# Lookup-table work moved one place later in a perceiver kernel

### What is the reference?

```python
x = x + _L0_xattn_ref(_layernorm(x), ctx_2048, ...)   # fp8-like cross attention, loop over 8 batches
x = x + _L0_attn_ref(_layernorm(x), ...)              # state-space layer
x = x + _L0_ffn_ref(_layernorm(x), Wr, Wg, Wu, Wd)    # 8 experts, the best 2 of each token
x = x + _L1_xattn_ref(_layernorm(x), ctx_2048, mask)  # "read" stage: masked attention over the context
x = x + _L1_attn_ref(_layernorm(x), Wq, Wk, Wv, Wo)   # rotary attention
x = x + _L1_ffn_ref(_layernorm(x), lut, gate_idx, up_idx, down_idx)

def _L1_ffn_ref(x, lut, gate_idx, up_idx, down_idx):
    def _ghost_linear(x, idx, lut):
        w = lut[idx]
        return jnp.einsum('bsh,oh->bso', x, w)
    gate = _ghost_linear(x, gate_idx, lut)
    up = _ghost_linear(x, up_idx, lut)
    h = jax.nn.silu(gate) * up
    return _ghost_linear(h, down_idx, lut)
```

### Which lines change?

In step 4 only two pieces are made in place of three, and the third goes to step 5, which passes one on in turn, and so on. Step 7 then has one term (5, 2) where it had (6, 0), and the place behind the loop (6, 0) where it had (6, 1). In the expert stage the leaves follow the silus of items 2, 3 and 5 in place of 2, 3 and 4. The last piece (7, 2) is made in the read stage: its leaf behind the first exponentials, its term behind `read_weights(0)`, its DMA issue behind the statistics of k = 3. The mask conversion on GpSimd now stands behind the issue of (6, 2) as well as of (6, 1).

```diff
 (loop_act, step)
-                if b:
-                    for m in range(3):
-                        leaf(act, b - 1, m)
+                for place in LUT_TERMS[b]:
+                    leaf(act, *place)
+                if b == 7:
+                    leaf(act, LUT_STEPS, 0)
+                    leaf(act, LUT_STEPS, 1)
...
         LUT_STEPS = 6
+        LUT_TERMS = {b: [(b - 1, m) for m in range(3)] for b in range(1, 4)}
+        LUT_TERMS[0] = []
+        LUT_TERMS[4] = [(3, 0), (3, 1)]
+        LUT_TERMS[5] = [(3, 2), (4, 0), (4, 1)]
+        LUT_TERMS[6] = [(4, 2), (5, 0), (5, 1)]
+        LUT_TERMS[7] = [(5, 2)]
...
 (loop_dve, step)
-                term(dve, b - 1, 0)
+                term(dve, *LUT_TERMS[b][0])
                 shift(b, k)
...
-                term(dve, b - 1, 1)
+                term(dve, *LUT_TERMS[b][1])
...
-                term(dve, b - 1, 2)
+                for place in LUT_TERMS[b][2:]:
+                    term(dve, *place)
...
             shift(7, 1)
-            term(dve, LUT_STEPS, 0)
+            term(dve, LUT_STEPS - 1, 2)
             sums(7, 1)
...
-            term(dve, LUT_STEPS, 1)
+            term(dve, LUT_STEPS, 0)
             for hf in range(2):
                 read_values(3, hf)
...
 (tail_act)
                 silu(n)
                 if n + 2 < NE - 2:
                     hi_of_experts(n + 2)
-                if 2 <= n <= 4:
-                    leaf(act, LUTN // 2 - 1, n - 2)
...
+                if n == 2:
+                    leaf(act, LUT_STEPS, 2)
+                elif n == 3:
+                    leaf(act, LUT_STEPS + 1, 0)
+                elif n == 5:
+                    leaf(act, LUT_STEPS + 1, 1)
...
             read_exponentials(0)
+            leaf(act, LUT_STEPS + 1, 2)
             copy_probs(0)
...
 (tail_pool)
-            add_terms(pool, LUT_STEPS, range(2))
+            add_terms(pool, LUT_STEPS, range(1))
...
-            add_terms(pool, LUT_STEPS, range(2, 3))
+            add_terms(pool, LUT_STEPS, range(1, 3))
...
-            add_terms(pool, LUT_STEPS + 1)
+            add_terms(pool, LUT_STEPS + 1, range(2))
             for k in (3, 4, 5):
                 for j in range(TT):
                     deviations_of(2 * k + 3 + j, slice(j, j + 1))
+                if k == 3:
+                    add_terms(pool, LUT_STEPS + 1, range(2, 3))
...
 (tail_dve)
                 add_expert(n - 1)
-                if n == 2:
-                    term(dve, LUT_STEPS, 2)
+                if n < 4:
+                    term(dve, LUT_STEPS, n - 1)
                 elif n < 6:
-                    term(dve, LUT_STEPS + 1, n - 3)
+                    term(dve, LUT_STEPS + 1, n - 4)
...
             read_weights(0)
+            term(dve, LUT_STEPS + 1, 2)
             add_read(0)
```

### Where does the old version spend its time?

The page is one execution under the profiler, slowest core; times in us unless marked ns, Lnnn a source line. Parts: engine busy times, 40 slices in busy tenths (PEclk is TensorE's granted clock), DMA queues, the critical chain, the costliest instruction groups (busy, mean ns, idle before and its releaser), DMA issues.

```text
span 424.7 us, 6862 instructions
## 1 busy us (share of the span) xinstructions
PE 413.5 (97%) x2424; PEld 292.0 (69%) x2430; DVE 346.8 (82%) x698; ACT 249.1 (59%) x781; POOL 35.8 (8%) x58
## 2 busy tenths in 40 slices
PE   8999999999999999999999999999999999999897
PEld 3454455788885757678676686785496799837496
DVE  5989999987999799689899998978887697746821
ACT  3477898688647778748986578564505263220220
POOL 0010000030000001001001000110010014101000
DMA  8699110501002015993555835698337979730000
GB/s 265 236 187 407 45 59 2 199 2 48 4 2 99 1 51 123 223 297 76 123 124 102 200 68 100 156 199 348 74 79 270 389 250 244 145 125 2 2 2 25
DMA packets 14591, 56.80 MB, mean 134 GB/s; under 512 B 1824, under 2 KB 2912, under 8 KB 13280
## 3 DMA queue, kind: packets, MB, share of 16 engines
q1 hardware_dynamic: 11104, 39.31, 25.3%
q0 software_dynamic: 3456, 17.11, 21.4%
HBM read 41.40 MB, written 0.26 MB: 98 GB/s over the span
## 4 chain that ended last, share of the span: by engine, by line
PE 77%; DVE 10%; issue 6%; ACT 3%; DMA 3%; POOL 0%; ACTq 0%; DVEq 0%; POOLq 0%
PE PS L482 11%; PE PS L1820 10%; PE PS L453 9%; PE PS L455 9%; PE PS L454 9%; PE PS L1849 3%; PE PS L535 3%; PE PS L1287 3%; DMA lutw_dt.float<-luttmp_dt.float 2%; PE PS L1835 2%; PE PS L492 1%; PE PS L1153 1%; PE PS L1295 1%; PE PS L1135 1%; PE PS L374 1%
## 5 line engine op out<-in xcount | busy, mean ns | idle before, releaser
L605 ACT ACTIVATE sq_dt.float<-PS 128x128 bf16<-128x128 f32 x256 | 67.0, 278 | 26.9 <-PE PS L455 20.4
L482 PE MATMUL PS<-s_dt.float,ctx_ring_dt.float 128*128 128x512 f32 x128 | 57.8, 593 | 0.0
L605 ACT ACTIVATION_READ_ACCUMULATOR sq_dt.float<-PS 128x1 f32 x256 | 53.6, 209 | 0.0
L453 PE MATMUL PS<-wkc_dt.float32r,ctx_hi_dt.float32r 128*128 128x512 f32 x128 | 51.5, 402 | 0.2
L455 PE MATMUL PS<-wkc_dt.float32r,ctxT_ring_dt.float32r 128*128 128x512 f32 x128 | 50.0, 390 | 0.0
L454 PE MATMUL PS<-wkT_dt.float32r,ctx_hi_dt.float32r 128*128 128x512 f32 x128 | 49.9, 390 | 0.0
L687 ACT ACTIVATE luttmp_dt.float<-low_bit_dt.float,vec_dt.float,small_dt.float 128x1536 f32<-128x1536 uint8 x24 | 38.5, 1654 | 8.5 <-DMA lutw_dt.float<-luttmp_dt.float 8.5
L1820 PE MATMUL PS<-wch_dt.float,xs_dt.float 128*128 128x512 f32 x96 | 42.0, 592 | 0.0
L482 PEld LDWEIGHTS PS<-s_dt.float,ctx_ring_dt.float 128*128 128x128 f32 x128 | 23.6, 190 | 23.6 <-issue 23.0
L700 POOL DMA_DIRECT2D lutw_dt.float<-luttmp_dt.float x21 | 18.2, 868 | 234.5 <-DVE luttmp_dt.float L694 234.5
L694 DVE SCALAR_TENSOR_TENSOR luttmp_dt.float<-idx_dt.float,luttmp_dt.float 128x1536 f32<-128x1536 uint8 x21 | 36.5, 1752 | 0.0
(11 more groups left out here) (305 smaller groups left out, 849.5 us busy)
## 6 DMA issues: line engine op xcount, KB each, us to landing
lutw_dt.float<-luttmp_dt.float POOLq DMA_DIRECT2D x21, 768.0 KB, 6.1
wch_dt.float<-in_chunks SPq DMA_DIRECT2D x5, 1024.0 KB, 8.1
ctxT_ring_dt.float<-in_ctxT SPq DMA_DIRECT2D x8, 512.0 KB, 3.4
ctx_ring_dt.float<-in_ctx SPq DMA_DIRECT2D x8, 512.0 KB, 3.5
keysT_dt.float<-in_ctxT SPq DMA_DIRECT2D x8, 512.0 KB, 6.9
keys_dt.float<-in_ctx SPq DMA_DIRECT2D x8, 512.0 KB, 7.3
zu_dt.float<-in_wproj SPq DMA_DIRECT2D x1, 2048.0 KB, 7.3
A_first_dt.float<-in_wproj SPq DMA_DIRECT2D x1, 2048.0 KB, 8.1
```

The costliest lines, as they stand in the source:

```text
L453: nc.tensor.matmul(o, x_hi, hi[:, c, :], start=c == 0, stop=False)
L482: last = nc.tensor.matmul(mix_bank(b, c), keysr[k][:, t, c * 128:c * 128 + 128], sS[k][:, t, :], start=t == 0, stop=t == KT - 1)
L605: last = nc.scalar.activation(sq[:, (4 * hf + g) * D:(4 * hf + g + 1) * D], key_bank(b, 2 * t + hf)[:, g * D:(g + 1) * D], ACT.Square, acc ...
```

### How long did it take before?

| | before |
|---|---|
| median of 3 runs | 426.92 us (426.8 to 428.3) |
| profiled execution, its own time | 426.5 us |
| its span | 424.7 us |
| granted TensorE clock | 1.0 |
| TensorE busy | 413.5 us (97%) |
| VectorE busy | 346.8 us (82%) |
| ScalarE busy | 249.1 us (59%) |
| GpSimd busy | 35.8 us (8%) |
| 24 leaves on ScalarE (L687) | 38.5 us, 1654 ns each |
| 21 terms on VectorE (L694), 128x1536 f32 | 36.5 us, 1752 ns each |
| 21 accumulating DMAs (L700) | 868 ns each on GpSimd, 6.1 us to landing |

### Faster or slower?

Change in run time: -0.41%.

The changed kernel took 425.73 us in the median of 15 runs (424.76 to 427.19), the kernel before 427.16 us beside it. The medians lie 1.43 us apart. The ratio is 0.9959, 95% interval 0.9946 to 0.9972: about 1.75 us less (1.2 to 2.3), and clear of the measurement's noise. (One run of before at 471.81 us is left out of the ratio.)

What follows compares the result with a forecast made beforehand. The prediction took TensorE to bound the kernel where the change acts, so only its holes counted. Closing two, with the read stage at cost 0, gave 426.92 - 0.54 - 0.60 = 425.8 us, range 424.8 to 427.1.

Steps and rivals of the forecast that it cites:

- TensorE sets the end where the change acts, and only its holes count: 196 to 290 us: TensorE works 35.47 of 36.00 us, then without a hole; moved work counts only where TensorE waited.
- The hole at step 5 is VectorE's, behind two terms of 3.42 us; without one it closes: Start of step 5: TensorE idle 0.54 us for VectorE's late first score read-out; one term fewer closes it, -0.54 us.
- VectorE would arrive some 1.7 us earlier: Start of step 5: without one of two terms, VectorE reaches its first score read-out some 1.7 us earlier.
- In the expert stage a leaf that waited 6.52 us for an adding DMA held up the silu of item 5; behind that silu it does no harm: Expert stage, leaf at 359.00: TensorE lost 0.60 us before the down product at 361.92; the hole closes, -0.60 us.
- The moved leaf ends near 360.7 us and the next silu can bear it: Expert stage: the leaf behind item 5's silu waits to about 359, ends near 360.7, ahead of the need for item 6's silu.
- The last piece costs nothing in the read stage: Read stage: idle 2.09 us on ScalarE for a 1.65 leaf, 2.31 on VectorE for a 1.75 term; cost 0.
- the rival of 428.4 us: Read stage: leaf, term and DMA issue each slip past their gaps; term (1.75) and issue (0.87) stand in the serial chain.
- The sum, 0.54 + 0.60 = 1.14 us: Whole kernel: the step 5 hole (0.54) and expert stage hole (0.60) taken from 426.92 us, giving 425.8 us.
- the 0.5% that was given the chance of 0.80: Whole kernel: time within 0.5% of before, chance 0.80; faster by over 0.5% had 0.14, slower by over 0.5% 0.06.

### Why was the prediction right, and which of its terms were too small?

The cause of the gain (about 1.75 us by the ratio of 0.9959, interval 0.9946 to 0.9972; 1.43 us between the medians) is that two holes in TensorE's nearly gapless work closed, that is, two stretches in which TensorE waited: one of 0.83 us at the start of step 5 of the loop, where VectorE was late, one of 0.87 us in the expert stage, where ScalarE stood behind a leaf that waited for a DMA. Together they are 1.70 us. From step 5 to item 4 of the experts TensorE needed 126.29 us before and after, and from the read scores to the last layer 29.54 us before and after. Six profiles bear this out: the stretch around the first hole took 24.97 or 24.98 us in the four kernels that have one table term less on VectorE ahead of step 5, and 25.80 us in the two that have both; the stretch around the second took 15.34 or 15.35 us in the four that have no leaf between the silus of items 4 and 5, and 16.22 and 16.29 us in the two that have it.

- **TensorE sets the end where the change acts, and only its holes count: right.** Its busy time stayed (413.5 and 413.6 us), while the span went from 424.7 to 423.0 us. Both gains reached the last layer whole.
- **The hole at step 5 is VectorE's, behind two terms of 3.42 us; without one it closes: right, though the terms were not all that made VectorE late.** Right ahead of them, from 220.34 us, VectorE split a weight matrix in four instructions, 4.62 us that only step 4 has. Ahead of step 6 VectorE had no such work and itself waited for ScalarE (0.65 us), and TensorE had no hole there. With the leaf of that piece kept in step 4 and only VectorE's term moved, the stretch from the mix product of step 4 (which weights the context with the probabilities) to that of step 5 took 24.98 us, against 24.97 with both moved and 25.80 before.
- **VectorE would arrive some 1.7 us earlier: too much.** Its first score read-out moved from 229.11 to 227.80 us, 1.31 us. It finished the remaining term early and then stood 0.42 us for ScalarE's reciprocal root of the key sums. The estimate from these rows is that taking the other term away too would not have brought the read-out further forward, as ScalarE's result would have come no sooner; no run tried it.
- **In the expert stage a leaf that waited 6.52 us for an adding DMA held up the silu of item 5; behind that silu it does no harm: right.** With one leaf alone put back behind the silu of item 4 in the changed kernel, the wait (6.60 us) and the hole (0.67 us idle) returned, and the expert stretch grew from 15.35 to 16.29 us. With the last leaf alone moved behind the silu of item 5 in the kernel before, the stretch shrank from 16.22 to 15.35 us. ScalarE took its instructions in order: the leaf that waited stopped the silu behind it, which ran at 355.57 us once it stood in front and at 360.57 us behind the leaf in the kernel before. The Trainium skill, page "PSUM — Partial Sum Buffer", section "Engine vs sequencer instructions", calls the queues of ScalarE, VectorE and GpSimd strictly first in, first out; the trace of the kernel before, with two silus in one row of 0.85 us from 360.57 right behind the late leaf, agrees.
- **The moved leaf ends near 360.7 us and the next silu can bear it: right.** It ran from 358.18 to 359.85, which in the time of the kernel before (0.86 us later) is 360.71. The silu of item 6 followed at 359.75 and its down product had no hole.
- **The last piece costs nothing in the read stage: right.** Without it, that stage and the rotary layer took 29.55 us up to the last layer, with it 29.54. Its margins are thin, 0.53 us on ScalarE, 0.45 on VectorE and 0.47 on GpSimd, and the rival of 428.4 us, in which leaf, term and DMA issue each slip past their gaps, did not come. On GpSimd the forecast left 0.85 us (done at 382.6, needed at 383.45); 0.47 us remained.
- **The sum, 0.54 + 0.60 = 1.14 us: each term too small.** The prediction took the idle figure in a row's brackets as what the hole costs. TensorE lost 0.83 and 0.87 us by them. The idle figure counts from the end of the last matmul's row, but without a hole the next matmul would not have waited for that end: at step 5 the rows are 0.39 us long and begin every 0.23 us, so 0.16 us are missing. And the matmul after the hole starts slowly: the next one came 0.34 us behind it in place of 0.23, another 0.11. Together 0.54 + 0.16 + 0.11 = 0.81 of the 0.83 us. In the expert stage the 16 products ahead have a row of 1.95 us where the next group otherwise starts after 1.78 (0.17 us), and the down group behind the hole took 1.83 us to the next start in place of 1.73 (0.10 us): 0.60 + 0.17 + 0.10 = 0.87. The Trainium skill, page "Perfetto Trace Analysis", section "Tensor Engine Instruction (MATMUL, LD_WEIGHTS)", says that TensorE's end times are estimated and not observed. The rows here, which overlap their successors by 0.16 us, fit with that but do not show it by themselves.

The predicted 425.8 us lay 0.07 from the measured median, in part by luck, as two errors cancelled: between the medians the gain was 1.43 us, 0.29 more than the forecast 1.14, and the kernel before measured 427.16 us beside it, 0.24 more than the 426.92 that the sum began with. By the trace (1.70 us) and the ratio (1.75 us) the gain was forecast some 0.6 us too small. The forecast gain of 1.14 us is a ratio of 0.9973, just outside the measured interval; the measured 0.41% lies within the 0.5% that was given the chance of 0.80.

### What carries over to other kernels?

Where one engine has hardly a hole, look for its idle rows one by one, ask which engine's instruction ended each late, and move only that. A row that waits for a DMA on an in-order engine belongs behind the work that is ready, not ahead of it. Read a hole's price from the starts of the same instructions on both sides, against a like place without a hole, not from the idle figure. Before comparing profiles of differences under a per cent, subtract the start of a landmark that the change cannot touch.

### What did the runs show of the hardware that was not expected?

A hole of TensorE cost 0.27 to 0.30 us more than its idle row in all four that could be compared: 0.54 cost 0.83 and 0.60 cost 0.87 in the kernel before, 0.53 cost 0.83 with only the last leaf moved, and 0.67 cost 0.94 us with the one leaf put back, at a granted clock of 1.00 on both sides.

The same opening instructions do not take equal time. The first product group that reads the key weights began at 7.72 us in the profile before, at 7.68 us in that of the changed kernel, at 8.14 with one leaf put back behind the silu of item 4, at 9.04 with only the last leaf moved, at 8.37 with one leaf kept in step 4 on ScalarE, and at 8.79 with the last piece left out. In two of them it waited visibly for that load, 0.72 us with the last piece left out and 0.94 us with only the last leaf moved (timeline, TensorE):

```profile
9.04 3.70 PE L1895 MATMUL PS<-raw_dt.float,consts_dt.float 128*128 128x512 f32 x8 [0.94 <-DMA raw_dt.float<-in_wk_nat]
```

The mix of step 4 then began, in the same order from the kernel before on, at 205.55, 205.52, 206.10, 206.98, 206.28 and 206.73 us, so all but at most 0.13 us of each difference dates from the first 9 us. That is why the kernel with one hole fewer (only the last leaf moved) showed a longer span, 425.3 us, than the kernel before, 424.7. This scatter of 1.5 us is nearly as large as the whole gain; only many runs, or landmarks, see through it. What makes the first microseconds longer in some executions, the late load or something ahead of it, was not tried.
